# The lead-in of a fused transformer block: first four batches, GpSimd, and load order rearranged

## The diff under test

- Loads: the first two batches of x go first, then the conditioning; the shift and scale weights go out on ScalarE's own queue. The rest of `w_ada` is moved two places up. The shifts and scales of the left part (`left_d`) are passed through memory in two halves, the first of them early.
- GpSimd now does the last two products of silu, clears `wf`, sets the ones in `vp`, takes the first two reciprocal roots one batch at a time, and normalises groups 1 and 2.
- Batches 0 and 1 are normalised, turned and modulated one at a time. ScalarE copies all of shift and scale.
- Batches 2 and 3 use the plain float32 left part too (`first_chunk(2, 4, ...)`), so that the product that spread shifts and scales over the partitions (`spread`) and `left_parts(1)` are gone.
- VectorE keeps the statistics, but those of group 2 come after the first maxima and those of group 3 after the maxima of batch 2, in unit 0.
- Twelve opening matmuls of `keep_warm` become eight, the later two become one.

```diff
+            x_load(0)
             sp.dma_start(cs[:, :, :], cond).then_inc(cond_in, 16)
-            x_load(0)
-            sp.dma_start(wa[:, :, 0:2 * D], w_ada[:, :, 0:2 * D]).then_inc(wa_in[0], 16)
             sp.dma_start(wm[:, C_K:C_Q], w_main[:, C_K:C_Q]).then_inc(wk_in, 16)
+            sp.wait_ge(wf_zero, 1)
             sp.dma_start(wf[0:2 * LEFT, :], w_few).then_inc(wf_in, 16)
+            sp.dma_start(few[:, :], masks).then_inc(few_in, 16)
             sp.dma_start(wm[:, C_Q:C_P], w_main[:, C_Q:C_P]).then_inc(wqv_in, 16)
             x_load(1)
-            sp.dma_start(few[:, :], masks).then_inc(few_in, 16)
+            sp.dma_start(wa[:, :, 2 * D:6 * D], w_ada[:, :, 2 * D:6 * D]).then_inc(wa_in[1], 16)
             x_load(2)
             left_rows_load(0, 0, C_P)
-            sp.dma_start(wa[:, :, 2 * D:6 * D], w_ada[:, :, 2 * D:6 * D]).then_inc(wa_in[1], 16)
             x_load(3)
+            left_rows_out(0)
             x_load(4)
             x_load(5)
             left_rows_load(1, C_P, C_F)
+            left_rows_in(0)
...
+            nc.gpsimd.memset(wf[:, :], 0.0).then_inc(wf_zero, 1)
...
+            pool.wait_ge(silu_step, 2)
+            nc.gpsimd.tensor_tensor(ct[:, 0, :], cs[:, 0, :], ce[:, 0, :], ALU.mult).then_inc(silu_ready, 1)
+            nc.gpsimd.tensor_tensor(ct[0:CBIAS, 1, :], cs[0:CBIAS, 1, :], ce[0:CBIAS, 1, :], ALU.mult).then_inc(silu_ready, 1)
+            pool.wait_ge(ones_set, 1)
+            for b in range(GB):
+                pool.wait_ge(ve_first, b + 1)
+                nc.gpsimd.tensor_tensor(rs[:, b:b + 1], ve[:, b:b + 1], mhalf[:, 0:1], ALU.pow).then_inc(rs_first, 1)
...
+            pool.wait_ge(slots_set, 1)
+            for r in range(VRING):
+                nc.gpsimd.memset(slots(r)[:, :, :, HD], 1.0).then_inc(slots_set, 1)
             pool.wait_ge(ones_set, 6)
+
+            def normalise_first(g):
+                for b in range(g * GB, (g + 1) * GB):
+                    pool.wait_ge(rs_ready, g)
+                    ins = nc.gpsimd.tensor_scalar(xn[:, g, b % GB, :], xs[:, b, :], mv[:, b, 0:1], rs[:, b:b + 1],
+                                                  ALU.subtract, ALU.mult)
+                ins.then_inc(xn_ready, 1)
...
-            rstd(0)
             rstd(1)
-            pool.wait_ge(first_ready, 1)
-            left_parts(1)
+            normalise_first(1)
+            weight_adds(0)
+            weight_adds(1)
             rstd(2)
-            for step in range(4):
-                weight_adds(step)
+            normalise_first(2)
+            pool.wait_ge(bl_in[0], 16)
             left_parts(2)
+            weight_adds(2)
+            weight_adds(3)
...
+            act.dma_start(wa[:, :, 0:2 * D], w_ada[:, :, 0:2 * D]).then_inc(wa_in[0], 16)
             act.wait_ge(cond_in, 16)
             nc.scalar.activation(ce[:, :], cs[:, :], ACT.Exp, scale=-1.0).then_inc(silu_exp, 1)
 
-
             act.wait_ge(ada_done, 1)
-            nc.scalar.activation(mod[:, 1, :], bank(3)[:, 0:B], ACT.Copy, bias=1.0).then_inc(mod_ready, 1)
-            nc.scalar.activation(modl[:, 1, :], bank(3)[0:LEFT, B:2 * B], ACT.Copy, bias=1.0).then_inc(mod_ready, 1)
+            for q in range(2):
+                nc.scalar.activation(mod[:, q, :], bank(2 + q)[:, 0:B], ACT.Copy, bias=float(q)).then_inc(mod_ready, 1)
+            for q in range(2):
+                nc.scalar.activation(modl[:, q, :], bank(2 + q)[0:LEFT, B:2 * B], ACT.Copy, bias=float(q)).then_inc(mod_ready, 1)
...
+            def modulate_first(b, src):
+                act.wait_ge((xt_first, xt_done)[b], 1)
+                nc.scalar.activation(ht[:, 0, tok(b)], src, ACT.Identity, bias=mod[:, 0, b:b + 1],
+                                     scale=mod[:, 1, b:b + 1]).then_inc(ht_ready, 1)
+
+            def left_first(G, src):
+                for b in range(G * GB, (G + 1) * GB):
+                    nc.scalar.activation(hlf[0:LEFT, b * N:(b + 1) * N], src[:, tok(b)], ACT.Identity,
+                                         bias=modl[:, 0, b:b + 1], scale=modl[:, 1, b:b + 1]).then_inc(hlf_ready, 1)
...
-            left_rows_copy(0, bank(0)[0:B])
             act.wait_ge(mod_ready, 4)
+            modulate_first(0, bank(1)[:, 0:N])
+            left_rows_copy(0, bank(0)[0:B, 448:448 + 2 * LEFT])
+            modulate_first(1, bank(2)[:, 0:N])
             act.wait_ge(few_in, 16)
-            modulate(0, bank(1))
             first_copies(0, bank(6)[:, 0:N], bank(7)[:, 0:N])
-            act.wait_ge(spread_done, 1)
-            nc.scalar.activation(bl_first[:, :, :].rearrange("p b w -> p (b w)"), bank(0)[:, 0:FIRST * 2 * LEFT],
-                                 ACT.Copy).then_inc(first_ready, 1)
             weight_casts(0)
             weight_casts(1)
-            first_copies(1, bank(3)[:, 0:N], bank(3)[:, N:2 * N])
-            left_rows_copy(1, bank(0)[0:B, P:P + 2 * LEFT])
+            first_copies(1, bank(3)[:, 0:N], bank(0)[:, 0:N])
+            left_rows_copy(1, bank(0)[0:B, 416:416 + 2 * LEFT])
             modulate(1, bank(1))
-            left_copy(1)
+            act.wait_ge(hlf_zero, 2)
+            left_first(1, bank(2)[0:LEFT, 0:GT])
             weight_casts(2)
-            weight_casts(3)
             exponents(0)
+            queries_copy(1)
             keys_copy(1)
-            queries_copy(1)
             modulate(2, bank(1))
             left_copy(2)
+            weight_casts(3)
...
-            nc.vector.memset(ones[:, :], 1.0).then_inc(set_by_dve, 1)
             nc.vector.memset(hlf[:, :], 0.0).then_inc(hlf_zero, 1)
             dve.wait_ge(hlf_zero, 1)
-            nc.vector.memset(hlf[0:2 * LEFT, :], 1.0).then_inc(set_by_dve, 1)
-            nc.vector.memset(wf[2 * LEFT:P // 2, :], 0.0).then_inc(set_by_dve, 1)
-            nc.vector.memset(wf[P // 2:P, :], 0.0).then_inc(set_by_dve, 1)
+            nc.vector.memset(hlf[0:2 * LEFT, :], 1.0).then_inc(hlf_zero, 1)
+            nc.vector.memset(hg[96:97, :, NCH - 1, :], 1.0).then_inc(set_by_dve, 1)
...
-            dve.wait_ge(silu_step, 2)
-            nc.vector.tensor_tensor(ct[:, 0, :], cs[:, 0, :], ce[:, 0, :], ALU.mult).then_inc(silu_ready, 1)
-            nc.vector.tensor_tensor(ct[0:CBIAS, 1, :], cs[0:CBIAS, 1, :], ce[0:CBIAS, 1, :], ALU.mult).then_inc(silu_ready, 1)
...
-            statistics(0)
+
+            dve.wait_ge(x_in[0], 16)
+            for b in range(GB):
+                nc.vector.bn_stats(st[:, b, :], xs[:, b, :]).then_inc(stat_step, 1)
+                dve.wait_ge(stat_step, b + 1)
+                nc.vector.bn_aggr(mv[:, b, :], st[:, b, :]).then_inc(mv_ready, 1)
+                dve.wait_ge(mv_ready, b + 1)
+                nc.vector.tensor_scalar(ve[:, b:b + 1], mv[:, b, 1:2], EPS, None, ALU.add).then_inc(ve_first, 1)
...
-            dve.wait_ge(rs_ready, 1)
-            normalise(0)
-            dve.wait_ge(ada_done, 1)
-            nc.vector.tensor_copy(mod[:, 0, :], bank(2)[:, 0:B]).then_inc(mod_ready, 1)
-            nc.vector.tensor_copy(modl[:, 0, :], bank(2)[0:LEFT, B:2 * B]).then_inc(mod_ready, 1)
-            dve.wait_ge(set_by_dve, 2)
+            for b in range(GB):
+                dve.wait_ge(rs_first, b + 1)
+                nc.vector.tensor_scalar(xn[:, 0, b, :], xs[:, b, :], mv[:, b, 0:1], rs[:, b:b + 1],
+                                        ALU.subtract, ALU.mult).then_inc((xn_first, xn_ready)[b], 1)
+            dve.wait_ge(hlf_zero, 2)
             dve.wait_ge(mod_ready, 4)
-            dve.wait_ge(xt_done, 1)
             for b in range(GB):
-                nc.vector.tensor_scalar(hlf[0:LEFT, tok(b)], bank(4)[0:LEFT, b * N:(b + 1) * N],
+                dve.wait_ge((xt_first, xt_done)[b], 1)
+                nc.vector.tensor_scalar(hlf[0:LEFT, b * N:(b + 1) * N], bank(4 - b)[0:LEFT, 0:N],
                                         modl[:, 1, b:b + 1], modl[:, 0, b:b + 1], ALU.mult, ALU.add).then_inc(hlf_ready, 1)
-            dve.wait_ge(rows_ready, 2)
-            dve.wait_ge(consts, 2)
-            nc.vector.tensor_tensor(spread[:, :, :], left_r[:, None, 0:2 * LEFT].to_broadcast([B, FIRST, 2 * LEFT]),
-                                    ident[0:B, GB:GB + FIRST, None].to_broadcast([B, FIRST, 2 * LEFT]),
-                                    ALU.mult).then_inc(spread_ready, 1)
...
+            mask_first(0, bank(5))
             keys_first(0, tok(0), bank(6)[:, 0:N])
-            mask_first(0, bank(5))
             statistics(1)
-            statistics(2)
-            dve.wait_ge(rs_ready, 2)
-            normalise(1)
...
+            dve.wait_ge(ones_set, 6)
             row_maxima(0, lambda: mask_first(1, bank(2)))
             add_maxima(0)
-            dve.wait_ge(rs_ready, 3)
-            normalise(2)
+            statistics(2)
             row_maxima(1)
             dve.wait_ge(k_done, 1)
-            nc.vector.tensor_tensor(km[:, 1, :, :], bank(5)[:, None, 0:GT].to_broadcast([P, PACK, GT]),
```

(156 more changed lines are left out.)

34 lines of the change are left out of this document (14 added, 20 removed).

## The program it belongs to

```python
B, N, D, H = 16, 128, 144, 16          # batches, tokens, width, heads; HD = 9, HID = 576
ada = silu(t_emb) @ w_ada + b_ada      # one row per batch
shift_a, scale_a, gate_a, shift_f, scale_f, gate_f = split(ada, 6, axis=-1)
x = x + gate_a[:, None] * attn(ln(x) * (1 + scale_a[:, None]) + shift_a[:, None])
h = ln(x) * (1 + scale_f[:, None]) + shift_f[:, None]
out = x + gate_f[:, None] * (gelu(h @ w_fc1 + b_fc1) @ w_fc2 + b_fc2)
```

## The kernel as it stood

| What | Before |
|---|---|
| Median of 3 runs | 155.69 us (155.26 to 155.84) |
| The profiled execution | 156.13 us, its span 154.1 us |
| PE busy, share of the span | 145.9 us, 95% |
| DVE busy | 98.8 us, 64% |
| ACT busy | 91.6 us, 59% |
| POOL busy | 82.6 us, 54% |
| Stretch 0 to 8.00 us: PE, DVE, ACT, POOL busy | 6.95, 4.63, 1.88, 3.68 us |
| Stretch 8.00 to 24.70 us | 13.80, 15.35, 12.27, 8.21 us |
| Stretch 24.70 to 45.00 us | 20.27, 15.38, 15.39, 10.84 us |
| Granted PE clock in each of these | 1.00 |

### Its profile

How to read it: one execution, slowest core, us unless ns; L and a number is a source line. 1 busy time by engine, 2 the same in 40 slices (tenths; PEclk the granted TensorE clock), 3 DMA queues, 4 the chain that set the end, 5 groups by cost and what they waited for, 6 DMA issues and landing times.

```text
span 154.1 us, 4975 instructions
## 1 busy us (share of the span) xinstructions
PE 145.9 (95%) x1941; PEld 116.5 (76%) x1941; DVE 98.8 (64%) x290; ACT 91.6 (59%) x215; POOL 82.6 (54%) x238
## 2 busy tenths in 40 slices
PE   7988798999999999999999999999999999999992
PEld 2666566687877778788878887776799889888882
DVE  6579899478698698898788888863263443111102
ACT  3057975477888585496477568558942652562240
POOL 7107741744685973682780883647658777412110
PEclk9999999999999999999999999999999999999999
DMA  2892350004720049100100000000000111110111
GB/s 72 245 268 56 96 189 4 22 16 137 195 79 18 19 98 210 34 7 4 28 5 4 24 7 0 6 0 4 0 0 4 40 40 38 43 38 0 38 38 38
DMA packets 11832, 8.35 MB, mean 54 GB/s; under 512 B 1097, under 2 KB 11138, under 8 KB 11810
## 3 DMA queue, kind: packets, MB, share of 16 engines
q1 hardware_dynamic: 11810, 8.05, 19.6%
HBM read 6.23 MB, written 1.20 MB: 48 GB/s over the span
## 4 chain that ended last, share of the span: by engine, by line
PE 78%; DVE 12%; issue 2%; ACT 2%; DMA 2%; SPq 2%; ACTq 0%; DVEq 0%
PE upper L1224 13%; PE upper L926 9%; PE lower L917 8%; PE upper L907 7%; PE lower L977 6%; PE upper L898 6%; PE upper L977 5%; PE upper L867 3%; DVE nm L725 3%; PE upper L933 2%; PE lower L954 2%; DVE nm L731 2%; DMA k<-kt 2%; PE lower L943 2%; PE upper L910 2%
## 5 line engine op out<-in xcount | busy, mean ns | idle before, releaser
L506 ACT ACTIVATE ex<-lower 128x1024 f32<-128x1024 f32 x32 | 31.0, 1020 | 23.0 <-PE lower L917 23.0
L725 DVE TENSOR_REDUCE nm<-upper 128x4 f32<-128x512 f32 x32 | 20.6, 685 | 6.6 <-PE upper L910 6.6
L1224 PE MATMUL upper<-w,hg 128*128 128x144 f32 (+2 forms) x160 | 21.3, 286 | 0.0
L1224 PEld LDWEIGHTS upper<-w,hg 128*128 128x128 f32 (+2 forms) x160 | 20.2, 189 | 0.6
L731 DVE TENSOR_REDUCE nm<-upper 128x8 f32<-128x1024 f32 x16 | 19.4, 1215 | 0.0
L556 ACT ACTIVATE hg<-lower 128x256 f32<-128x256 f32 (+1 forms) x21 | 7.9, 382 | 16.9 <-PE lower L978 16.7
L926 PE MATMUL upper<-ex,vp 128*32 128x128 f32 x512 | 17.3, 276 | 0.4 <-DVE nm L725 0.4
L372 POOL TENSOR_TENSOR km<-kt,few 128x768 f32<-128x768 f32 x6 | 8.8, 1468 | 15.2 <-ACT kt L528 15.2
L907 PE MATMUL upper<-km,qt 32*128 32x384 f32 x128 | 14.8, 531 | 1.1 <-DVE qa L739 0.6
L835 DVE TENSOR_TENSOR fr<-upper,gates 128x144 f32<-128x144 f32 x16 | 4.7, 305 | 16.3 <-PE upper L1224 16.2
L926 PEld LDWEIGHTS upper<-ex,vp 128*32 128x32 f32 x512 | 13.0, 109 | 2.6 <-issue 0.9
(11 more groups left out here) (161 smaller groups left out, 337.0 us busy)
## 6 DMA issues: line engine op xcount, KB each, us to landing
gates<-gate_d SPq DMA_DIRECT2D x1, 1152.0 KB, 7.4
out_x<-yo SPq DMA_DIRECT2D x7, 144.0 KB, 1.9
gates<-gate_d SPq DMA_DIRECT2D x1, 864.0 KB, 6.3
xs<-in_x SPq DMA_DIRECT2D x4, 144.0 KB, 2.6
xs<-in_x SPq DMA_DIRECT2D x2, 288.0 KB, 5.7
bl<-left_d SPq DMA_DIRECT2D x1, 512.0 KB, 4.9
qt<-kt SPq DMA_DIRECT2D x6, 64.0 KB
k<-kt SPq DMA_DIRECT2D x24, 9.0 KB
```

Of the source, the lines that this page charges most:

```text
L506: nc.scalar.activation(ex[:, b % 2, 2 * i:2 * i + 2, :], lower[:, 2 * i:2 * i + 2, :], ACT.Exp, scale=SCALE).then_inc(ex_ready, 1)
L725: nc.vector.tensor_reduce(nm[:, r, TILE * j + MROW:TILE * j + MROW + 4], bank(4 + j).rearrange("p (h m) -> p h m", h=4), AX.X, ALU.max, ne ...
L1224: mm = nc.tensor.matmul(bank(6 + b)[:, 0:D], hg[0:n, g % 2, c, b * N:(b + 1) * N], w2[0:n, c, :], start=(c == 0), stop=(c == NCH - 1))
```

## Timing with the edit

The kernel now needs 3.4% more time.

The changed kernel takes 161.37 us (median of 5 runs, 159.81 to 163.24), the one before 155.35 us (155.16 to 155.84): a ratio of 1.0338, 95% interval 1.0272 to 1.0404. It is slower by 3.4%, and its runs scatter more. (Ratios here leave out single disturbed runs, so they can lie under the quotient of the medians, which is 1.0388.) The profiled execution of the changed kernel took 161.65 us.

The account below looks back on a forecast made before the run. TensorE was taken as nearly saturated from unit 0, so unit 0's start decides the time. Terms 1.3 + 1.2 + 0.5 - 0.4 = 2.6 us move it from 23.9 to near 21.3 us, giving 153.1 us, range 151.8 to 155.3.

Parts of the forecast that it names:

- the opening: Before shift and scale products: eight warming matmuls for twelve let them start 1.3 us earlier, a gain of 1.3 us.
- before the first maxima: VectorE's lead-in: without group 1's normalising and group 2's statistics, the maxima wait for the scores instead, gaining 1.2 us.
- group 3's statistics: VectorE ahead of unit 0: these statistics and two fills leave, the scores bound again, an estimated gain of 0.5 us.
- the plain float32 left part: Lead-in on TensorE: using it for group 1 lengthens TensorE's chunks, an estimated cost of 0.4 us on the chain.
- its way to end slower: Lead-in: fewer warming matmuls keep TensorE at opening pace, doubling products and scores, with GpSimd's chain late; 156.8 us, slower 0.11.
- a late chain on GpSimd: Lead-in: GpSimd's chain from group 2's root to its left parts late; priced only within the slower case, 156.8 us, 0.11.
- the estimate of 4.8 us: Opening: silu products end at 4.8 us instead of 4.45 us, with conditioning second in its queue and GpSimd forming the last.
- Nothing later was to give it back: From unit 0 on: gates and second shift and scale move with the units, so the 2.6 us gain stays.

## Review

### Why the prediction was wrong

The prediction said 153.1 us, faster by 2.6 us from an earlier unit 0: 1.3 us from the opening, 1.2 us before the first maxima and 0.5 us from group 3's statistics, less 0.4 us for the plain float32 left part. The change measured 161.37 us, slower by 6.0 us. The step that failed first is the opening: the sum counts four warming matmuls fewer as time saved and puts the pace of what follows at nothing.

**The main cause: TensorE at half pace through the lead-in, because eight opening matmuls take the place of twelve.** With those twelve put back alone, the changed kernel took 158.81 us instead of 161.37 us (157.99 to 159.50 against 159.81 to 163.24 us), and in the profiled runs the first values of unit 0 came 3.3 us earlier (25.09 against 28.38 us) and the span fell from 159.5 to 156.0 us. With eight, the products of batches 0 and 1 took 0.43 us for each half until about 16.4 us, with twelve 0.22 us from the first ones on. In the new order all three profiled runs with eight were at half pace beyond 15 us, and all three with twelve were at full pace before batch 0's products. The prediction had this as its way to end slower, together with a late chain on GpSimd, at 156.8 us, and gave slower only 0.11: the mechanism of that rival was right, its price and chance far too small. It did not ask how the kernel before came from 0.42 us for 512 columns in its opening to full pace in its first real products. The profile's mean clock could not warn of it: it reads 1.00 in both kernels.

The Trainium skill, "TensorE: Matmul & The Clock Gate", Part 1 ("What's actually happening"), says that "the default state is throttled, and activity releases the throttle", with 1.2 GHz as the clock of the throttled state and 2.4 GHz as that of the other. The traces agree on the start and on the two levels: every profiled run begins at 0.42 to 0.43 us for 512 columns, and its products later take half the length, 0.22 instead of 0.43 us. What releases the throttle they leave open.

**It is not the wait behind the eight matmuls.** With the conditioning loaded first, the shift and scale products followed them with no gap (4.43 us), the half pace stayed until about 15.5 us, and the kernel took 161.03 us. TensorE is recorded as busy without a gap from 1.04 to 7.9 us there, so work alone did not bring the rise by then. Nor do the eight always cost that much: in the kernel before, eight instead of twelve took 156.66 us against 156.06 us; there the pace rose during the opening, and fell again from 7.4 to 11.0 us. Why the pace rises or stays down, and why the old order mostly escapes, stays open.

**The shift and scale products were to start 1.3 us earlier.** They started 0.74 us earlier on the chain, at 5.40 us, since the conditioning behind x landed at 4.02 us and the steps from there to the products took 1.38 us; the estimate of 4.8 us for that moment was 0.6 us too early. They then took 2.66 us instead of 1.42 us, so they ended later, at 8.06 against 7.56 us.

**Group 3's statistics, moved on VectorE from ahead of unit 0 into it, were to gain 0.5 us.** The sign was wrong. Behind the maxima of batch 2, their root on GpSimd and the normalising come so late that TensorE waits 1.38 us in unit 0. Putting the statistics back alone took batch 1's values from 7.76 to 6.32 us behind batch 0's and the profiled span from 159.5 to 158.2 us; with twelve opening matmuls it took the time from 158.81 to 156.96 us. Most of the wait is the normalising, 1.91 us instead of 0.6 us, beside 1.47 us of masking on GpSimd; with the statistics back it takes 0.61 us, with GpSimd idle beside it.

**Taking group 1's normalising and group 2's statistics off VectorE was to gain 1.2 us before the first maxima.** It gained about 0.4 us. The work did leave VectorE, and its first maxima then waited for the scores, as forecast, but the scores came no sooner. Counted from the first turning of batch 0, right behind the shift and scale products, so that the opening is left out, the scores start after 3.66 us in the kernel before (7.49 to 11.15 us) and the first maxima after 5.31 us (12.80 us). With twelve opening matmuls and group 3's statistics ahead of unit 0 again (156.96 us) it is 3.73 and 4.94 us (8.01 to 11.74 and 12.95 us), and with GpSimd's fills moved ahead of its silu products as well (156.31 us against 155.97 us for the kernel before) 3.75 and 4.95 us (7.06 to 10.81 and 12.01 us). That the maxima start 0.94 us earlier with the fills moved is thus TensorE's opening, whose pace rose earlier in that profiled run, and not the fills. What the fills cost shows where the rise is early and they are not moved: with twelve matmuls alone the first maxima start 5.60 us behind the turning (7.18 to 12.78 us), because batch 1's normalising, at 1.9 us beside GpSimd's fill of `vp`, stands before batch 0's products in TensorE's order. How often the rise is early is not known.

Of the 0.8 us by which the maxima are ahead of the kernel before with the fills moved, 0.26 us are left at the first values of unit 0 (24.43 against 24.69 us), because behind them the chain runs through group 2's root and normalising on GpSimd, 0.73 and 1.69 us, and its left parts. The same normalising took 0.72 us on VectorE: GpSimd takes 0.85 us a batch, VectorE 0.35 us. The prediction named GpSimd's chain as a danger and priced it only together with the pace.

**Nothing later was to give it back, and the plain float32 left part was to cost 0.4 us.** Nearly right. With the twelve matmuls, the statistics and the fills put right, 0.4 us are given back between the values of batch 0, 0.26 us earlier than in the kernel before, and those of batch 3, 0.14 us later (42.68 against 42.54 us). The value product of batches 2 and 3 in plain float32 is the likely cause of most of it, though this was not tested alone: in the changed kernel's chain its left half is 0.24 us for each, in the kernel before 0.06 and 0.07 us.

So of the 5.4 us of span lost, by profiled runs that undo one thing after the other: 3.5 us to the pace (159.5 to 156.0), 1.1 us to the statistics (to 154.9), 0.3 us to the fills and an earlier rise of the pace, which these two runs do not part (to 154.6), and 0.5 us to the rest against 154.1 us. By the medians the shares are 2.6 us for the matmuls, 1.9 us for the statistics and 0.6 us for the last step, so each share is known to about a microsecond.

### What to carry to other kernels

Before taking filler matmuls out of an opening, look at the length of the first real products, at known columns, and where it halves: time saved on filler is lost several times over if the engine's real work then runs at half pace, and that can differ from run to run. When work is moved to GpSimd or later in VectorE's order, see which VectorE instructions will then stand beside it, and price the whole chain behind it (root, normalising, query sum), not only the instruction that leaves.

### What the runs showed of the hardware

- The granted clock of the profile leaves out the half pace at the start. It reads 1.00 from 1 to 5 us, where 512 columns take 0.42 us; when the pace fell in the middle of the lead-in it read 0.53 for that stretch, with 0.63 us recorded for a pair that takes 0.39 us at 1.00. A mean clock of 1.00 therefore does not mark the better run: with eight matmuls in the kernel before, 157.57 to 157.83 us at 1.00 and 155.82 to 156.66 us at 0.988 to 0.989; with twelve in the changed kernel the other way round, 157.99 and 158.13 us at 1.00, 159.49 and 159.50 us at 0.989. Whether the slow ones at 1.00 were at half pace from their start is not shown, as none of them was profiled.
- The moment at which the pace first rises differs between profiled runs that open alike: with twelve opening matmuls in the new order the matmuls took 4.57, 5.30 and 4.63 us, as the rise came within them or, in the second, only in the products behind them.
- Normalising 128x144 float32 on VectorE, 0.35 us alone, took 1.90 us beside a 1.49 us fill on GpSimd and up to 1.49 us beside a 1.47 us product on GpSimd. It ended just behind the other engine each time: 8.65 us against 8.56 us for the fill, 33.28 us against 33.19 us for the product. The Trainium skill, "SBUF — State Buffer", section "Who interferes with whom", has VectorE and GpSimd share a pair of ports, where `tensor_scalar` in a two-port mode and GpSimd exclude each other and the loser "fully blocks". These rows agree with a full block, though no run shows which mode the instruction used, and moving the fill away alone took the 1.90 us back to 0.35 us.
- The same instruction takes 0.85 us on GpSimd, 2.4 times VectorE's 0.35 us.
